# Two-stage graph and expert kernel: one SiLU pass, the fc2 bias on VectorE, 71 tiles, earlier padding, first graph reordered

## What was changed

- The activation: before, Tanh and Identity on ScalarE and two VectorE products for each of the 4 column groups; now one Silu on ScalarE and one VectorE operation.
- The fc2 bias: before, a 3-row matmul into each of the two halves of the output; now a table on all partitions, scaled once by GpSimd, which VectorE adds as it moves the fc2 result from PSUM to SBUF. ScalarE then scales by the gate from SBUF.
- 71 tiles: the first fc1 stands ahead of the loop and the last fc2 behind it, and no fc2 works on zeros.
- The tile table comes from four operations over all experts at once instead of three for each expert.
- Padding rows are written as soon as the fill of the experts is known, by two queues, beside the last scatter.
- Token numbers and gates are copied out of the loaded rows early, which frees the rows' buffer, and copied again once the scatters of two tiles before have landed.
- The first graph: ScalarE converts the adjacency after the two transposed copies; TensorE's weight products use another bank and so don't wait for those copies; the mean product of layer 1 comes after the source and destination sums.

```diff
-TILES = 2 * TOK // SLOTS + E1
+TILES = 2 * TOK // SLOTS + E1 - 1
@@ sync
+            eng.wait_ge(s_link[(B - 1) % U], LAST[(B - 1) % U])
+            eng.dma_start(fc2b, a["fb2"]).then_inc(s_b2, 16)
+            write_padding(eng, range(0, E1, 2))
...
-            for e in range(E1):
-                r = eng.value_load(basei[0:1, e:e + 1], min_val=0, max_val=E1 * REGION)
-                eng.dma_start(rows[bass.ds(r, SLOTS), :].rearrange("(s p) d -> p s d", p=P), pad).then_inc(s_padw, 16)
             eng.wait_ge(s_padw, 16 * E1)
-            eng.wait_ge(s_add, 48)
+            eng.wait_ge(s_add, ADD0)
@@ gpsimd
-            eng.wait_ge(s_table, 1)
-            eng.dma_start(out[TOK:TOK + SLOTS, :].rearrange("(s p) d -> p s d", p=P), pad[:, :, 0:D]).then_inc(s_add, 16)
-            eng.dma_start(rows[E1 * REGION:, :].rearrange("(s p) d -> p s d", p=P), pad).then_inc(s_add, 16)
-            eng.dma_start(brow2, parts_d[:, NB0:NB]).then_inc(s_add, 16)
+            eng.wait_ge(s_b2, 16)
+            eng.tensor_scalar(fc2b, fc2b, SZ, 0.0, ALU.mult, ALU.add).then_inc(s_b2s, 1)
+            eng.wait_ge(s_pad, 1)
+            for s in range(2):
+                eng.dma_start(out[TOK + s * P:TOK + (s + 1) * P, :], pad[:, s, 0:D]).then_inc(s_add, 16)
+                eng.dma_start(rows[E1 * REGION + s * P:E1 * REGION + (s + 1) * P, :], pad[:, s, :]).then_inc(s_add, 16)
@@ scalar
+                if (name, u, i) != ("link", 0, 0):
+                    step(name, u, i)
+                if (name, u, i) == ("xt0h1", 0, 0):
+                    step("link", 0, 0)
...
+            write_padding(eng, range(1, E1, 2))
...
-                        eng.activation(th[c], pmm[c][:, 0:SLOTS], ACT.Tanh, scale=0.5 / SZ, bias=bsel[:, v, c:c + 1]).then_inc(s_th, 1)
-                        eng.activation(z1[c], pmm[c][:, 0:SLOTS], ACT.Identity, scale=0.5 / SZ * SX / SZ,
-                                       bias=bsel[:, v, HC + c:HC + c + 1]).then_inc(s_th, 1)
+                    eng.activation(th[c], pmm[c][:, 0:SLOTS], ACT.Silu, scale=1.0 / SZ, bias=bsel[:, v, c:c + 1]).then_inc(s_th, 1)
...
+            def scale_out(i, n, q):
+                eng.wait_ge(s_yb, at(i, 2, n + 3))
+                eng.wait_ge(s_sel, at(i, 2, n + 1))
+                for s in range(2):
+                    ins = eng.activation(ys[q][:, s, :], ys[q][:, s, :], ACT.Copy, scale=gsel[:, q, s:s + 1])
+                ins.then_inc(s_ys, 1)
@@ tensor, sd0 and row
                     if u == 0 and i == 0:
-                        attention_vectors(o, bank_of(0, ("s", 0, 2)))
-                        layer1_mean(bank_of(0, ("s", 0, 3)))
+                        attention_vectors(bank_of(0, ("s", 0, 1)), bank_of(0, ("s", 0, 2)))
                     xt_at(0)
+                    o = bank_for(("sd",))
...
                     l = int(name[3])
+                    if u == 0 and i == 0 and l == 0:
+                        layer1_mean(bank_of(0, ("s", 0, 3)))
@@ tensor, tiles
-                        eng.matmul(o, ones[0:3, :], brow2[:, bass.ds(e * D, D)], start=True, stop=False)
...
+            hidden(0, 0, 0)
+            eng.wait_ge(s_gx[1], 16)
+            turn_tile(1)
             with eng.Fori(0, TILES // 2) as i:
+                for q in range(2):
+                    hidden(i, q + 1, 1 - q)
+                    eng.wait_ge(s_gx[q], at(i, 16, 32))
                     turn_tile(q)
+                    expert_out(i, q, q)
+            expert_out(TILES // 2, 0, 0)
@@ vector
-                        eng.scalar_tensor_tensor(th[c], th[c], 1.0, z1[c], ALU.add, ALU.mult).then_inc(s_silu, 1)
...
+            def add_bias(i, n, q):
+                e = eng.value_load(tile_expert[0:1, bass.ds(i * 2 + n + 1, 1)], min_val=0, max_val=E1 - 1)
+                eng.wait_ge(s_col, at(i, 4, 2 * n + 2))
+                eng.wait_ge(s_add, at(i, 64, 32 * n + 32))
+                eng.tensor_copy(tsel[:, q, :], tcol[:, q, :])
+                eng.tensor_copy(gsel[:, q, :], gcol[:, q, :]).then_inc(s_sel, 1)
+                eng.wait_ge(s_yp, at(i, 2, n + 1))
+                bias = fc2b.rearrange("p (e d) -> p e d", e=E1)[:, bass.ds(e, 1), :].to_broadcast([P, 2, D])
+                eng.tensor_tensor(ys[q], (pf if q else psm)[:, :].rearrange("p (s d) -> p s d", s=2), bias, ALU.add).then_inc(s_yb, 1)
```

More of the change, by code:

```diff
@@ L36 @@
 ROW = D + E1 + 1
-TILES = 2 * TOK // SLOTS + E1
-TABLE = TILES + 3
+TILES = 2 * TOK // SLOTS + E1 - 1
+TABLE = TILES + 4
 SX = 16.0
@@ L130, in build @@
         rwh, rwl = sb("rwh", [P, KC, E0], F16), sb("rwl", [P, KC, E0], F16)
-        NB = E0 * D + D + E1 * D
+        NB = E0 * D + D
         BSP = NB // P
-        NB0 = E0 * D + D
-        brow = sb("brow", [3, NB0], BF16)
-        brow2 = ewh[0:3, :, :].rearrange("p k f -> p (k f)").bitcast(BF16)
+        brow = sb("brow", [3, NB], BF16)
         f1h, f2h = sb("f1h", [P, E1, KC, 2 * HID], F16), sb("f2h", [P, E1, HC, D], F16)
@@ L158, in build @@
         adj = sb("adj", [P, T, N], I32)
+        fc2b = adj[:, :, :].rearrange("p t n -> p (t n)").bitcast(F32)
         xin = [slot_sb("xin", u, [T, D]) for u in range(U)]
@@ L201, in build @@
         zero8 = sb("zero8", [1, E1])
-        tex, tst, tge = (xin[2][0:1, k, 0:TABLE] for k in range(3))
+        words = xin[2][0:1, :, :].rearrange("p t d -> p (t d)")
+        reached = words[:, 0:E1 * TABLE].rearrange("p (e j) -> p e j", e=E1)
+        tex, tst, tge = (words[:, (E1 + k) * TABLE:(E1 + k + 1) * TABLE] for k in range(3))
         tile_expert, tile_row = sb("tile_expert", [1, TABLE], I32), sb("tile_row", [1, TABLE], I32)
@@ L209, in build @@
         th = [S[0][:, c, 0:SLOTS] for c in range(HC)]
-        z1 = [S[0][:, c, SLOTS:2 * SLOTS] for c in range(HC)]
         av = [S[2][:, c, 0:SLOTS] for c in range(HC)]
@@ L213, in build @@
         gsel, tsel = sb("gsel", [P, 2, 2]), sb("tsel", [P, 2, 2], I32)
-        bsel = sb("bsel", [P, 2, 3 * HC])
+        bsel = sb("bsel", [P, 2, 2 * HC])
+        gcol, tcol = sb("gcol", [P, 2, 2]), sb("tcol", [P, 2, 2], I32)
         def bank(name):
@@ L286, in build @@
         s_table = sem("tile_table_ready")
+        s_pad = sem("padding_ready")
+        s_b2, s_b2s = sem("fc2_bias_loaded"), sem("fc2_bias_scaled")
+        s_col = sem("tile_columns_copied")
+        s_yb = sem("expert_out_biased")
         s_padw = sem("padding_written")
@@ L295, in build @@
         s_th = sem("hidden_act_ready")
-        s_silu = sem("silu_ready")
         s_av = sem("gated_ready")
@@ L383, in wait, with write_padding @@
                 self.eng.wait_ge(self.s, self.n)
+        ADD0 = 64
+        def write_padding(eng, experts):
+            eng.wait_ge(s_pad, 1)
+            for e in experts:
+                r = eng.value_load(basei[0:1, e:e + 1], min_val=0, max_val=E1 * REGION)
+                eng.dma_start(rows[bass.ds(r, SLOTS), :].rearrange("(s p) d -> p s d", p=P), pad).then_inc(s_padw, 16)
         block = ctx.enter_context(nc.Block())
@@ L422, in _ @@
             eng.wait_ge(s_bst, 48)
-            eng.dma_start(brow[:, :], parts_d[:, 0:NB0]).then_inc(s_bl, 16)
+            eng.dma_start(brow[:, :], parts_d[:, :]).then_inc(s_bl, 16)
             for g in range(1, B):
@@ L454, in _ @@
                 for v in range(2):
-                    hold(eng, s_sel, at(i, 2, v + 2))
+                    hold(eng, s_col, at(i, 4, 2 * v + 2))
                     hold(eng, s_gtr, at(i, 2, v + 1))
@@ L461, in _ @@
                 eng.wait_ge(s_gx[v], 16 * (TILES // 2 + 1))
-            eng.wait_ge(s_add, 48 + TILES * 2 * 16)
+            eng.wait_ge(s_add, ADD0 + TILES * 2 * 16)
         @block.gpsimd
         def _(eng):
-            for s, n in ([(s, XR_FIRST) for s in s_xr] + [(s, USED_FIRST) for s in s_used] + [(s_wsp, 1), (s_av, HC), (s_sel, 1)]
+            for s, n in ([(s, XR_FIRST) for s in s_xr] + [(s, USED_FIRST) for s in s_used] + [(s_wsp, 1), (s_yb, 2)]
                          + [(s, 16) for s in s_store]):
@@ L533, in _, with scatter @@
             run_graphs("gpsimd", step)
-            eng.wait_ge(s_table, 1)
-            eng.dma_start(out[TOK:TOK + SLOTS, :].rearrange("(s p) d -> p s d", p=P), pad[:, :, 0:D]).then_inc(s_add, 16)
-            eng.dma_start(rows[E1 * REGION:, :].rearrange("(s p) d -> p s d", p=P), pad).then_inc(s_add, 16)
-            eng.dma_start(brow2, parts_d[:, NB0:NB]).then_inc(s_add, 16)
-            with eng.Fori(0, TILES // 2) as i:
[L541 to L547, removed]
+            eng.wait_ge(s_b2, 16)
+            eng.tensor_scalar(fc2b, fc2b, SZ, 0.0, ALU.mult, ALU.add).then_inc(s_b2s, 1)
+            eng.wait_ge(s_pad, 1)
+            for s in range(2):
+                eng.dma_start(out[TOK + s * P:TOK + (s + 1) * P, :], pad[:, s, 0:D]).then_inc(s_add, 16)
+                eng.dma_start(rows[E1 * REGION + s * P:E1 * REGION + (s + 1) * P, :], pad[:, s, :]).then_inc(s_add, 16)
+            def scatter(i, c, q):
+                hold(eng, s_ys, at(i, 2, c + 1))
```

(182 more changed lines are left out.)

30 lines of the change are left out of this document (5 added, 25 removed).

## What the kernel has to compute

```python
# x: 8192 tokens x 256; 8 experts, fc1: 256 -> 1024, fc2: 512 -> 256
logits = einsum('btd,ed->bte', ln(x), router_w) + router_b
topk_val, topk_idx = top_k(logits, 2)
cw = scatter of softmax(topk_val) over the 8 experts
h = einsum('btd,efd->btef', ln(x), fc1_w) + fc1_b
h1, h2 = split(h, 2)
a = silu(h1) * h2
y = einsum('bteh,edh->bted', a, fc2_w) + fc2_b
x = x + einsum('bted,bte->btd', y, cw)
```

## Where the time went without the edit

| what | value |
|---|---|
| time, median of 3 | 1800.97 us (1798.16 to 1801.94) |
| the profiled execution: time, span | 1801.87 us, 1799.7 us |
| busy share TensorE, VectorE, ScalarE, GpSimd | 90%, 76%, 63%, 34% |
| of 1150 to 1400 us, busy: TensorE, VectorE, ScalarE, GpSimd | 249.4, 164.1, 167.3, 88.0 us |
| granted TensorE clock, 1150 to 1400 us | 1.00 |
| ScalarE identity pass of the activation (L662), VectorE product of it (L1292), each x288 | 468 ns, 425 ns |
| GpSimd issue of one scatter-add (L546) | 1563 ns |
| end of the last fc2, end of the span | 1790.43 us, 1799.7 us |

### One profiled run, no edit

One profiled execution on the slowest core, in us unless ns is written; L12 is line 12 of the kernel. 1 busy time (PEld: TensorE's weight loads), 2 busy tenths in 40 slices (PEclk: granted clock), 3 DMA queues, 4 the chain that ended last, 5 costly groups with the idle time before them and its releaser, 6 DMA issues.

```text
span 1799.7 us, 37564 instructions
## 1 busy us (share of the span) xinstructions
PE 1614.2 (90%) x10749; PEld 1199.5 (67%) x10797; DVE 1361.0 (76%) x4269; ACT 1124.9 (63%) x2442; POOL 603.8 (34%) x645
## 2 busy tenths in 40 slices
PE   4789988988988988999999883699999999999997
PEld 3465666656656656566665643588888888888886
DVE  3589899899889889988978866466666666666665
ACT  2466666666657666766766643366666666666665
POOL 1233354244344335313312322133333333333333
PEclk9889889988988988989898886799999999999999
DMA  4211231232122122111200411333333333333333
GB/s 155 71 53 54 71 107 37 78 99 69 54 92 89 46 80 90 53 54 60 72 13 25 150 58 60 80 59 59 59 59 59 59 59 59 59 59 59 59 59 59
DMA packets 91936, 121.39 MB, mean 67 GB/s; under 512 B 9664, under 2 KB 70976, under 8 KB 91846
## 3 DMA queue, kind: packets, MB, share of 16 engines
q1 hardware_dynamic: 54614, 73.09, 13.5%
q0 software_dynamic: 27136, 36.81, 12.4%
q10 hardware_dynamic: 10096, 10.39, 1.7%
HBM read 66.62 MB, written 53.65 MB: 67 GB/s over the span
## 4 chain that ended last, share of the span: by engine, by line
PE 77%; DVE 14%; DMA 3%; issue 2%; ACT 2%; POOL 1%; SPq 1%; POOLq 0%; ACTq 0%; DVEq 0%
PE bank L885 19%; PE bank L793 12%; PE bank L903 11%; PE bank L817 10%; PE bank L832 4%; PE bank L783 3%; PE bank L775 3%; PE bank L721 3%; DVE top L1094 2%; PE bank L814 2%; DVE top L1110 2%; PE bank L861 2%; DVE xn L1098 2%; PE bank L840 2%; PE bank L900 2%
## 5 line engine op out<-in xcount | busy, mean ns | idle before, releaser
L885 PE MATMUL bank<-xt,f1h 128*128 128x256 f16 x2304 | 384.0, 274 | 1.6 <-DVE xt L1279 1.6
L546 POOL DMA_INDIRECT out<-whx,tsel x144 | 225.0, 1563 | 448.0 <-ACT whx L678 337.5
L885 PE MATMUL bank<-xt,late 128*128 128x256 f16 x1152 | 315.3, 274 | 0.0
L1292 DVE SCALAR_TENSOR_TENSOR S<-S 128x256 f32<-128x256 f32 x288 | 122.4, 425 | 173.3 <-ACT S L662 168.7
L885 PEld LDWEIGHTS bank<-xt,f1h 128*128 x2304 | 226.2, 98 | 29.2 <-issue 2.0
L903 PE MATMUL bank<-f2h,xn 128*128 x1152 | 213.7, 274 | 0.0
L661 ACT ACTIVATE S<-bank,bsel 128x256 f32<-128x256 f32 x288 | 136.6, 474 | 89.6 <-PE bank L885 82.4
L793 PE MATMUL bank<-whx,S 128*128 128x256 f32 x704 | 184.3, 408 | 1.2 <-ACT S L625 0.6
L903 PE MATMUL bank<-late,xn 128*128 x576 | 157.0, 273 | 0.0
L793 PEld LDWEIGHTS bank<-whx,S 128*128 128x128 f32 x704 | 139.3, 207 | 23.3 <-issue 4.0
L1294 DVE SCALAR_TENSOR_TENSOR S<-bank,bsel,S 128x256 f32<-128x256 f32 x288 | 139.4, 484 | 10.2
(11 more groups left out here) (283 smaller groups left out, 3733.1 us busy)
## 6 DMA issues: line engine op xcount, KB each, us to landing
pay<-rows SPq DMA_DIRECT2D x74, 265.0 KB, 2.8
adj<-in_adj SPq DMA_DIRECT2D x16, 1024.0 KB, 7.7
late<-in_f SPq DMA_DIRECT2D x24, 512.0 KB, 4.0
low_d<-late SPq DMA_DIRECT2D x24, 256.0 KB, 4.3
xin<-in_x SPq DMA_DIRECT2D x11, 512.0 KB, 5.4
out<-xr ACTq DMA_DIRECT2D x11, 512.0 KB, 2.9
late<-low_d SPq DMA_DIRECT2D x8, 512.0 KB, 7.5
late<-in_x SPq DMA_DIRECT2D x5, 512.0 KB, 5.3
```

The lines of the kernel that those rows point to most:

```text
L546: eng.indirect_dma_start(out, bass.IndirectOffsetOnAxis(tsel[:, q, s:s + 1], 0), ys[q][:, s, :], None, compute_op=ALU.add).then_inc(s_add, 16)
L885: ins = eng.matmul(pmm[c][:, half * SLOTS:(half + 1) * SLOTS], w[:, bass.ds(e, 1), k, f:f + P].rearrange("p e f -> p (e f)"), gxh[v][:, s, ...
L1292: eng.scalar_tensor_tensor(th[c], th[c], 1.0, z1[c], ALU.add, ALU.mult).then_inc(s_silu, 1)
```

## Measured

Change in run time: -3.3%.

The changed kernel takes 1740.47 us (1738.8 to 1740.91, 4 runs), the one before in the same rounds 1799.76 us: a ratio of 0.9666 (0.9655 to 0.9678), 59 us less. The forecast was 1746 us with a range of 1735 to 1758 us.

A forecast was written before the change was run, and what follows sets the result against it. TensorE was taken as the bound from about 1140 us on, before and after the change. The terms summed as 1801 - 38 - 8.9 - 6 - 4 + 2.5 = 1746 us, range 1735 to 1758.

The forecast's parts named there:

- the bias matmuls: Tile loop: without fc2's two bias matmuls a tile gets 0.42 to 0.64 us shorter, likely 0.54; 71 tiles save 38 us.
- Both stay under 8.4 us, so TensorE remains the bound.: Tile loop: ScalarE loses four 468 ns passes; VectorE loses four of 425 ns, gains about 0.7 us; both under 8.4 us.
- One tile less: Tile loop: the tile that is gone saves another 8.9 us.
- Handover: Between stages: padding writes beside the scatter leave only GpSimd's bias scaling and four stores after it, about 6 us earlier.
- First graph: Start of the kernel: TensorE no longer waits for the copy; the gw1 load near 15.8 us limits, about 4 us earlier.
- Tail: End of the kernel: last two scatters stay in turn and VectorE's bias pass is added, about 2.5 us given back.
- The other side: Tile loop: if the longer handoff makes TensorE wait over 0.9 us in each of 71 tiles, no faster, about 1805 us.

## Looking back

### Why the prediction was right, and where its terms were off

**The main cause.** The forecast had the bias matmuls as the largest term, and they are the main cause of the 59 us: in the second stage TensorE ran almost without a pause, 8.93 us a tile, and the two 3-row matmuls in front of fc2 took 0.64 us of it. Left out of the kernel before, with nothing else changed, they gave 34.6 us of the 59 (1763.9 against 1798.5 us in the same rounds). Put back into the changed kernel as matmuls of ones and zeros, they made it 1782.6 us instead of 1740.5, 42 us more, and the tile was 8.93 us again.

**Their size.** The forecast took 0.21 to 0.32 us for each and 0.54 us a tile, 38 us. The upper bound was the right one: the 1.42 us of the twelve matmuls behind it against 1.31 us at fc1's pace belong to the bias matmul as well, for both halves, 45 us by the traces (71 x 0.64). The price hangs on the 3 rows. The same number of matmuls with 128 rows cost 15 us instead of 42 us, 0.109 us each, and in that trace their weight loads ran ahead of the stream, while a load for 3 rows began only with its own matmul, and so did the load for 128 rows behind it. The Trainium skill, "TensorE: Matmul & The Clock Gate", section "Step-by-step: what each phase is for", says that the load of the next weights is pulled ahead of matmuls in flight, if the groups of rows don't conflict or the load goes to the spare weight buffer, and that a load's time doesn't depend on its rows. The loads are indeed 0.09 and 0.10 us, but at the change from 128 rows to 3 and back no load is ahead in these traces, and the starts of the matmuls are 0.21 us apart there instead of 0.109. That the late load makes the gap is read from the timeline; no run tried it apart from the rows. Section "Why this matters for your kernels" of that page says a single matmul of 32 rows takes the time of one of 128. The single matmuls of 3 and of 128 rows agree with that (0.28 and 0.27 us in the traces), but what one adds to a stream of 128-row neighbours does not, 0.32 us against 0.109 us, and there the measurement decides.

**"Both stay under 8.4 us, so TensorE remains the bound."** This is what the forecast concluded from the busy time of VectorE and ScalarE in a tile. The conclusion held for the change as it was made, the argument did not: it compared sums of busy time with the tile. With Tanh and Identity back in the changed kernel, VectorE was busy for 79% and ScalarE for 71% of the time, and the kernel still took 1751.0 us, 10.5 us more: a chain (fc1's last group, two passes over it on ScalarE, three on VectorE, then the low part of the next tile's rows on VectorE) ended later than fc2, and fc1 stood behind it for 0.14 us in each tile. That chain is off the path while fc2 takes 3.26 us with its bias and comes onto it when fc2 takes 2.62 us. So the one-pass SiLU, which the forecast gave no share, is worth about 10 us beside the bias: the kernel before without bias matmuls stopped at 8.43 us a tile too. On its own it should be worth nothing in the tiles, since TensorE ran there almost without a pause before; that run was not made. The forecast's sum would have been the same for the kernel with the old activation, whose 1751.0 us lie in the range as well.

**One tile less.** 8.9 us forecast: one fc1 with its transposes, 5.7 us, and one fc2, 3.3 us. The instruction counts agree (fc1's high-weight matmuls from 2304 to 2272, which is 32 a tile), but it was not tried alone. From the first tile's transposes to the second tile's fc1, 2.5 us of this show and not 3.3. The fc2 on zeros had covered the time in which the second tile's rows were made ready, and TensorE now waits 1.8 us there; against that, the first fc1 took 7.31 us and not 8.25. That part is luck and no gain of the change: the first fc1 starts at the lower clock after the wait for the rows (matmuls 0.21 us apart, then 0.109; a mean granted clock of 0.64 before and 0.73 after), and over the traces of all eight kernels run here it takes anything from 6.8 to 8.25 us. The second stage also had about 3 us of small pauses before and has none after (busy 631.2 of 634 us before, 100.0 of 100 us after). The forecast has no term for them. The chain before shows where they come from: at four places, some 135 us apart, a load of rows (2.7 to 3.2 us) is issued only after a scatter-add has landed (about 4 us), and the transposes stand for it. The changed kernel copies token numbers and gates out early, so that the rows' buffer doesn't wait for that landing, and its chain has no such place; no run put this part back alone.

**Handover.** By the forecast the first tile's rows stood behind the eight padding writes, and only a scaling and four stores would be left there. 6 us were forecast, 4.8 us are there by the traces. The mechanism was right: with the eight padding writes back behind the table, the kernel took 1747.0 us and not 1740.5. What stands there now is the landing of GpSimd's four stores. They are issued by 1121.0, and the chain shows 4.79 us from the issue of the last to its landing, longer than the 2.98 us of the padding write before.

**First graph.** The new order was to bring the first graph about 4 us forward. Its first logits were ready 4.6 us earlier (VectorE reads them at 23.22 instead of 27.81 us). 3.0 us of that are left at the first graph's row product: two VectorE passes in between, 0.17 us each before, took 1.03 and 0.88 us, and two GpSimd passes of 1.05 and 1.04 us, which before were over by then, ran beside them. At the end of stage one it is 4.0 us, and with the old order put back alone the kernel took 1743.6 us, 3.1 us more. The bound named, the landing of the gw1 weights near 15.8 us, is the one the trace shows (16.06).

**Tail.** 2.5 us given back was forecast, 4.5 us were (9.3 us from the last fc2 to the end before, 13.8 after). The last part of the chain after (L1351 adds the bias, L707 scales, L560 is the scatter-add):

```profile
1722.32 0.70 DVE whx L1351
...
1723.45 0.50 ACT whx L707
...
1726.76 3.74 DMA out<-whx,tsel
...
1731.25 1.56 POOL out L560
```

The last tile's scatter starts only when the one before has landed, 3.74 us after its issue at 1726.76, and GpSimd needs another 0.75 us to begin. Before, that landing lay under a whole fc1. So the last fc2, which ends at 1724.8 us, is not on the path: the chain leaves TensorE at the end of the fc2 before it, at 1722.18, and runs through VectorE's bias pass, ScalarE's scale and two scatters in turn. The forecast named this and gave it too little.

**The sum.** 38 + 8.9 + 6 + 4 - 2.5 = 54 us was forecast. By the traces it is 45.4 (bias) + 5.7 + 3.3 (the tile) + 3.3 (pauses) + 4.0 (first graph) + 4.8 (handover) - 0.8 (first tile: 1.8 waited, about 1 back) - 4.5 (tail) = 61 us of span. The loop was sized too small, the tail and the handover too well, and the errors cancelled in part: the total was nearer than its terms deserved. The other side, a handoff that holds TensorE up by over 0.9 us a tile and gives 1805 us, did not happen: from 1149 us to the end of the last fc2 but one the chain is TensorE's alone. Its price was off too: 0.9 us on each of 71 tiles would give 1810 us from 1746, and 0.77 us would do to eat up the 54 us.

### What to carry to other kernels

A matmul of few rows in a full TensorE stream can cost more than its columns say, here 0.32 us where one of 128 rows costs 0.109 us: look at the gap ahead of it and behind it, see whether the weight loads there still run ahead, and compare twelve neighbours with twelve elsewhere. When TensorE's own part of a turn shrinks, ask which chain between engines was just short enough before; add up its steps from the last matmul of a group to the first that needs the result, since busy shares of 70 to 80% don't show it, and count the passes that stand ahead of it in its engine's own order. A last step that is moved out of a loop lays bare what the loop had covered: here the landing of a scatter-add, and the readiness of the second tile.

### What the runs showed of the hardware

- A bias matmul of 3 rows between matmuls of 128 rows costs 0.32 us, three times the 0.109 us of one with 128 rows, type, columns and address being the same. Whether the small row count or the change of it does this, these runs don't tell apart.
- The changed kernel has one table load on ScalarE more than the kernel before, ahead of the first SiLU of the second stage. The last function before it is the exponential of the routing weights; with Tanh at that place behind the same exponential, in the kernel before and in the run with the old activation, there is no load:

```profile
L693 ACT ACT_TABLE_LOAD  x1: 1283/1283/1283, 1134.5 to 1134.5; - x1
```

  It lies beside the first fc1 and costs nothing that the chain shows. The Trainium skill, "ScalarE: Activation LUTs", section "What ACT_TABLE_LOAD costs", gives 1283 ns for such a load; this trace agrees.
- A scale from SBUF is no faster than from PSUM on ScalarE: 501 ns for 128x256 (L707 after) against 471 ns (L678 before).
